# Mamba and FFN block on eight cores: the order of the semaphore waits in front of VectorE's drives

## Chip, cores and metric

The kernel runs on the eight cores of one Trainium2 chip. Each core works on four of the 32 rows of the input, and no core talks to another. The metric is the device time of the slowest core, in microseconds. Of the five engines, TensorE (PE in the profile; its weight loads are PEld) does the matrix products, VectorE (DVE) and GpSimd (POOL) elementwise work, ScalarE (ACT) activations and copies, SyncE (SP) issues the DMAs.

## What is computed

Cut to its core, for x of 32 x 512 x 256 (rows, steps of time, model width), all in f32:

```
xn = layernorm(x)
x1 = mamba(layernorm(xn) * g + b) + xn
ff = (silu(xn @ w_gate.T) * (xn @ w_up.T)) @ w_down.T        # 256 -> 768 -> 256
out = x + x1 + ff

mamba(v): xi, z = split(v @ W_in)                            # 512 channels each
          u = silu(causal_conv4(xi) + conv_b)
          dt, B, C = split(u @ W_xp)                         # 16, 16 and 16 columns
          delta = softplus(dt @ W_dt + dt_bias);  A = -exp(A_log)
          for every step t and each of the 16 states n:
              h[n] = exp(delta[t] * A[n]) * h[n] + (delta[t] * u[t]) * B[t, n]
              y[t] = sum over n of h[n] * C[t, n]
          return ((y + u * D_skip) * silu(z)) @ W_out
```

## The kernel before

**The recurrence.** For every row a core goes over 4 tiles of 128 channels and, in each, over 8 pairs of states: 32 steps a row, 128 in all. A step is this line of work, on tiles of 128 channels by 2 x 512 elements:

- the decay: ScalarE makes `exp(DELTA * negA)` with two activations (`decays`, L911), into a ring of four SBUF tiles (`decay`) or into one PSUM tile (`decay_p`);
- the drive: `delta * u` (called `du`) times the row of B (in `BC`). In 85 steps VectorE makes it into the one PSUM tile `drive` (`drives`, L1077), with its scan right behind or soon after. In 43 steps GpSimd makes it in the SBUF ring `h` (`pool_drive`, L1200);
- the scan: VectorE runs the recurrence over time as one `tensor_tensor_scan` (`scan`, L1107), into `h`;
- the weighing: GpSimd multiplies `h` by the row of C (`weigh`, L1187);
- the sum: TensorE transposes and adds `h` into the PSUM tile `y_du` (`add_step`, L700).

**Everything else** (layer norms, products, convolution, gates, FFN; `stage` on each engine) lies between the steps. Four tables say behind which step each stage stands on each engine, `STEP_KINDS` says who makes each drive and `DRIVE_SPOTS` at which scan it stands. Each engine runs its instructions in the order in which they are written. The next row's first stages lie in the steps of the row before. In every step VectorE has its scan, and between the scans its drives, the taps of the convolution (L994), the gates (L1010, L1042), statistics (L948, L954) and residual sums (L1049).

**What a drive on VectorE waits for.** Because `drive` is one tile, a drive must wait until the last scan that read it is done; this is a wait of VectorE for its own work (`scanned`, counted up by each scan). It must also wait for ScalarE's copy of `du` in PSUM (`du_copied`, one copy for each tile of 8 steps; the stage DUP, L861) and, in a row's first tile, for the DMA that brought the row of B (`bc_in`, one for each pair of states). The first two drives of all read other tiles (`du_made`, `spread_filled`), and the very first waits for two drained banks (`drained`) in place of a scan.

**How several waits of one instruction are compiled.** An instruction carries one wait itself. Of the waits that are written ahead of it, the first is the one that it carries. The others go into wait instructions of the engine's sequencer that stand ahead of it, up to two in each. They are named DVEq (the q is for the queue of the sequencer) and EVENT_SEMAPHORE in the trace, under the source line of a wait that they hold; in the kernel before L1072 is `dve.wait_ge(scanned, before_of[g] + 1)`.

The scan waits for its drive first, and then for other engines (from `scan`, cut):

```python
dve.wait_ge(drive_made, own_before[g] + 1)
...
dve.wait_ge(decay_made, g + 1)
if g >= H_RING:
    dve.wait_ge(summed, g - H_RING + 1)
```

Of the kernel before, what the change touches and what calls it, by code (L numbers as in the profile page):

```python
# [204 lines left out]
EARLY = 2  # L205
# [50 lines left out]
def mamba_ffn_rows(nc, x, vectors, w_in, w_xp, w_dt, w_out, w_gate, w_up, w_down, ident, rows_out, out):  # L256
# [5 lines left out]
    TT, KD, CT, HT = L // P, D // P, DI // P, HID // P  # L262
# [11 lines left out]
    def stages_of(engine):  # L274
        found = []
        for row, plan in enumerate(plans):
            for order, ((name, i), steps) in enumerate(plan.items()):
                step = steps[ENGINES.index(engine)]
                if step is not None:
                    found.append((STEPS * row + step, row, order, (name, i, row)))  # L280
        at = {}
        for step, _, _, stage in sorted(found):
            at.setdefault(min(max(int(step // 1), -1), NB * STEPS), []).append(stage)
        return at
# [37 lines left out]
    with ctx:  # L322
        def sb(name, shape, dt=F32):
            return ctx.enter_context(nc.sbuf_tensor(name, shape, dt))

        def ps(name, shape):
            return ctx.enter_context(nc.psum_tensor(name, shape, F32))

        def sem(name):
            return ctx.enter_context(nc.semaphore(name))  # L330
# [39 lines left out]
        BC = sb("BC", [P, BC_SLOTS, 4, L])  # L370
# [13 lines left out]
        def du(tile):  # L384

            return (XC if tile < 2 else YGT)[:, tile:tile + 1, :]
# [5 lines left out]
        y_du = ps("y_du", [P, 2, L])  # L392
        yT = y_du[:, 0, :]
        drive = ps("drive", [P, 2, L])
        decay_p = ps("decay_p", [P, 2, L])
        du_p = y_du[:, 1:2, :]
# [5 lines left out]
        eye_in, vectors_in = sem("eye_in"), sem("vectors_in")  # L402
# [13 lines left out]
        warm_tile_made, spread_filled, spread_made, edge_made = sem("warm_tile_made"), sem("spread_filled"), sem("spread_made"), sem("edge_made")  # L416
        bc_in = [sem(f"bc_in{n}") for n in range(BC_SLOTS)]
        du_made, du_copied, direct_made = sem("du_made"), sem("du_copied"), sem("direct_made")
# [25 lines left out]
        def bc_slot(row, pair):  # L444

            n = PAIRS * row + pair
            return n % BC_SLOTS, 16 * (n // BC_SLOTS + (pair >= EARLY))

        def wait_bc(eng, row, pair, part):

            if row == 0 and pair < EARLY:
                eng.wait_ge(spread_made, EARLY * part + pair + 1)
            else:
                n, arrivals = bc_slot(row, pair)
                eng.wait_ge(bc_in[n], arrivals)
# [93 lines left out]
        def _(pe):  # L549
            def open_bank(name, i, row):  # L550

                bank, n = fill_at[name, i, row]
                if n > 1:
                    pe.wait_ge(drained[bank], n - 1)
                return general[bank], filled[bank]
# [17 lines left out]
            def stage(name, i, row):  # L573
                if name in ("LN", "LN2"):

                    bank, done = open_bank(name, i, row)
                    for t in range(TT):
                        pe.wait_ge(xn_made if name == "LN" else xh_made, TT * row + t + 1)
# [86 lines left out]
                elif name == "SPREAD":  # L665

                    part, pair = divmod(i, EARLY)
# [35 lines left out]
                last.then_inc(summed, 1)  # L703

            for f in pe_stages.get(-1, []):
                if f == ("LN2", 0, 0):
                    pe.wait_ge(eye_in, 16)
                stage(*f)
            for b in range(NB):
                for s in range(STEPS):  # L710
                    for f in pe_stages.get(STEPS * b + s, []):
                        stage(*f)
                    add_step(b, s)
            for f in pe_stages.get(STEPS * NB, []):
                stage(*f)
# [224 lines left out]
        def _(dve):  # L940
# [110 lines left out]
            def drives(b, s):  # L1051
                tile, pair = divmod(s, PAIRS)
                g = STEPS * b + s
                if by_pool[g]:
                    return
                n, _ = bc_slot(b, pair)
                if g < EARLY:
                    dve.wait_ge(du_made, 1)
                    dve.wait_ge(spread_filled, g + 1)
                    du_from, b_from = du(0), (decay_p if g == 0 else y_du)[:, :, :]  # L1060
                else:
                    dve.wait_ge(du_copied, CT * b + tile + 1)
                    if tile == 0:
                        wait_bc(dve, b, pair, 0)
                    du_from, b_from = du_p[:, :, :], BC[:, n, 0:2, :]
                if in_sbuf[g]:
                    if g >= H_RING:
                        dve.wait_ge(summed, g - H_RING + 1)
                    elif g == H_RING - 1:
                        dve.wait_ge(spilled, 16)  # L1070
                elif before_of[g] >= 0:
                    dve.wait_ge(scanned, before_of[g] + 1)  # L1072
                else:
                    for n_spare, fills in enumerate(spare_fills):
                        dve.wait_ge(drained[BANKS + n_spare], fills)
                made = h[:, g % H_RING, :, :] if in_sbuf[g] else drive[:, :, :]
                nc.vector.tensor_tensor(made, du_from.to_broadcast([P, 2, L]), b_from, ALU.mult).then_inc(drive_made, 1)  # L1077

# [52 lines left out]
            for b in range(NB):  # L1131
                for s in range(STEPS):
                    g = STEPS * b + s + 1
                    if g == 1:
                        for ahead in drives_after[False].get(-1, []):
                            drives(*divmod(ahead, STEPS))
                    for ahead in drives_before[False].get(g - 1, []):
                        drives(*divmod(ahead, STEPS))
                    scan(b, s)
                    for ahead in drives_after[False].get(g - 1, []):  # L1140
                        drives(*divmod(ahead, STEPS))
                    if g == EDGE_STEP:
                        clear_edge()
                    if g == NB * STEPS:
                        weigh_last()
                    for f in dve_stages.get(STEPS * b + s, []):
                        stage(*f)
# [124 lines left out]
```

## Time and profile before

| | |
|---|---|
| median of 3 runs (lowest to highest) | 500.95 us (500.74 to 502.37) |
| the profiled execution | 502.75 us |
| its span on the slowest core, core 1 | 500.9 us |
| spans of the eight cores | 494.6 to 500.9 us |
| mean granted clock of TensorE | 0.98 and 0.96 of full speed on cores 0 and 1, 0.84 to 0.87 on cores 2 to 7 |
| busy on core 1 | DVE 93%, POOL 84%, PE 84%, ACT 73% of the span |

A span goes from a core's first to its last instruction. "Idle before" is the time in which an engine had nothing to run ahead of an instruction; only a gap of 150 ns or more gets the name of a releaser behind it. Times in the timeline are rounded to 10 ns, and an instruction's time reaches to the acknowledgement of its writes, so that the next one of its engine can start before it ends.

### The profile page before, as it was taken

To read this page: it belongs to the slowest core of one execution; us is meant where nothing else is said; L and a number is where in the kernel's file an instruction comes from. 1 tells how busy PE (TensorE), PEld (TensorE's weight loads), DVE (VectorE), ACT (ScalarE), POOL (GpSimd) and SP (SyncE) were. 2 spreads that over 40 slices of the span, in tenths; PEclk is the share of its full clock that TensorE was granted. 3 is DMA by queue.
4 is the path that set the end of the run, shared out by engine and by line. 5 is a ranking of instruction groups with operands and counts; after the bars stand their busy time and mean duration, and the time that the engine had idled before them with its cause. 6 is when DMAs were issued, how large, how long until landed. Compare 5 with 4: busy or idle time off the path is not lost. (4 is left out here: it accounts for less than half of the span.)

```text
span 500.9 us, 6316 instructions; the slowest of 8 cores (494.6 to 500.9 us)
## 1 busy us (share of the span) xinstructions
PE 420.8 (84%) x2184; PEld 299.5 (60%) x2184; DVE 464.3 (93%) x368; ACT 363.2 (73%) x542; POOL 422.9 (84%) x197
## 2 busy tenths in 40 slices
PE   7978958897989897798888979798887897978886
PEld 6335746575547874484457856557455785545774
DVE  4777999999989999999999999999999999999994
ACT  3689999598988487598949668768889733676330
POOL 2007998589899899969799999999999999999981
PEclk9999998899989898999999999989999988999999
DMA  7668301001498200101176400100388301000001
GB/s 188 201 169 307 135 0 42 1 2 43 101 271 282 103 21 1 43 2 42 21 272 266 177 22 22 43 1 0 64 262 283 127 22 54 10 1 1 1 0 42
DMA packets 16799, 45.63 MB, mean 91 GB/s; under 512 B 1264, under 2 KB 11376, under 8 KB 12928
## 3 DMA queue, kind: packets, MB, share of 16 engines
q1 hardware_dynamic: 16480, 44.98, 28.2%
q8 instruction: 17, 0.28, 0.2%
q10 hardware_dynamic: 288, 0.26, 0.2%
q14 instruction: 14, 0.11, 0.1%
HBM read 39.99 MB, written 5.24 MB: 90 GB/s over the span
## 5 line engine op out<-in xcount | busy, mean ns | idle before, releaser
L1187 POOL TENSOR_TENSOR h<-h,BC 128x1024 f32<-128x1024 f32 x128 | 299.8, 2365 | 52.7 <-ACT BC L835 31.3
L1107 DVE TENSOR_TENSOR_SCAN h<-decay,drive 128x1024 f32<-128x1024 f32 x83 | 188.8, 2275 | 1.2
L700 PE MATMUL y_du<-eye,h 128*128 128x128 f32 x1024 | 135.9, 281 | 20.8 <-POOL h L1187 12.0
L700 PEld LDWEIGHTS y_du<-eye,h 128*128 128x128 f32 x1024 | 120.6, 145 | 51.9 <-issue 25.2
L911 ACT ACTIVATE decay<-DELTA,negA 128x511 f32<-128x511 f32 x170 | 111.8, 711 | 1.7 <-DVE h L1107 1.6
L1077 DVE TENSOR_TENSOR drive<-y_du,BC 128x1024 f32<-128x1024 f32 x83 | 102.1, 1230 | 10.0 <-DMA BC<-rows_out 2.5
L1107 DVE TENSOR_TENSOR_SCAN h<-decay_p,h 128x1024 f32<-128x1024 f32 x43 | 98.0, 2279 | 0.4 <-ACT decay_p L911 0.3
L911 ACT ACTIVATE decay_p<-DELTA,negA 128x511 f32<-128x511 f32 x86 | 55.7, 681 | 23.4 <-DVE h L1107 22.7
L1200 POOL TENSOR_TENSOR h<-YGT,BC 128x1024 f32<-128x1024 f32 x23 | 54.6, 2374 | 7.7 <-PE y_du L700 7.7
L728 ACT ACT_TABLE_LOAD x46 | 59.0, 1283 | 2.5 <-PEq L1268 1.7
L561 PE MATMUL general<-XNT,W_u 128*128 128x512 f32 x96 | 47.4, 622 | 8.0 <-DVE HG L1010 4.9
L561 PE MATMUL general<-XNT,W_g 128*128 128x512 f32 x96 | 47.4, 624 | 5.5 <-DVE XHT L1049 3.1
L568 PE MATMUL general<-W_d,HG 128*128 128x256 f32 x192 | 45.3, 388 | 3.8 <-DVE HG L1010 2.6
L1200 POOL TENSOR_TENSOR h<-XC,BC 128x1024 f32<-128x1024 f32 x20 | 47.5, 2373 | 0.0
L568 PEld LDWEIGHTS general<-W_d,HG 128*128 128x128 f32 x192 | 36.3, 195 | 9.7 <-issue 3.6
L588 PE MATMUL general<-XHT,W_in 128*128 128x512 f32 x56 | 30.6, 690 | 6.8 <-DVE CPRE L994 4.3
L994 DVE SCALAR_TENSOR_TENSOR CPRE<-general,vecs,CPRE 128x511 f32<-128x511 f32 (+2 forms) x42 | 30.8, 744 | 5.9 <-ACT CPRE L785 4.9
L599 PE MATMUL general<-W_in,XHT 128*128 128x128 f32 x256 | 32.0, 280 | 2.9 <-DVE CPRE L994 2.1
L561 PEld LDWEIGHTS general<-XNT,W_u 128*128 128x128 f32 x96 | 17.1, 195 | 27.1 <-issue 13.5
L599 PEld LDWEIGHTS general<-W_in,XHT 128*128 128x128 f32 x256 | 30.1, 193 | 4.7 <-issue 4.5
L568 PE MATMUL general<-W_out,YGT 128*128 128x256 f32 x128 | 30.0, 381 | 0.3 <-ACT YGT L888 0.3
L561 PEld LDWEIGHTS general<-XNT,W_g 128*128 128x128 f32 x96 | 17.4, 197 | 21.3 <-issue 14.0
(101 smaller groups left out, 408.2 us busy)
## 6 DMA issues: line engine op xcount, KB each, us to landing
BC<-rows_out SPq DMA_DIRECT2D x30, 1024.0 KB, 6.4
XHT<-out SPq DMA_DIRECT2D x4, 512.0 KB, 3.8
out<-XHT SPq DMA_DIRECT2D x8, 256.0 KB, 2.2
CPRE<-x SPq DMA_DIRECT2D x3, 512.0 KB, 7.4
out<-CPRE SPq DMA_DIRECT2D x3, 512.0 KB, 3.0
W_in<-w_in SPq DMA_DIRECT2D x2, 512.0 KB, 9.6
rows_out<-xp_rows SPq DMA_DIRECT2D x8, 128.0 KB, 3.6
HG<-w_gate SPq DMA_DIRECT2D x1, 768.0 KB, 9.5
```

Of the source, the lines that this page charges most:

```text
L561: last = pe.matmul(bank[0:w.shape[-1], :], w, moving(c), start=(c == 0), stop=(c == tiles - 1))
L568: last = pe.matmul(bank[:, t * D:(t + 1) * D], moving(c)[:, (2 * half + t) * P:(2 * half + t + 1) * P], weight(c), start=(start and c == t ...
L588: last = pe.matmul(bank[:, :], W_in[:, c, i * P:(i + 1) * P], XHT[:, c, :], start=(c == 0), stop=(c == KD - 1))
L599: last = pe.matmul(bank[:, t * P:(t + 1) * P], XHT[:, c, t * P:(t + 1) * P], W_in[:, c, DI + i * P:DI + (i + 1) * P], start=(c == 0), stop ...
L700: last = pe.matmul(yT[:, t * P:(t + 1) * P], h[:, (STEPS * b + s) % H_RING, j, t * P:(t + 1) * P], eye[:, :], is_transpose=True, start=(pa ...
L728: act.preload_act_table_set(needed)
L911: last = nc.scalar.activation(place[:, j, 1:L], DELTA[:, tile, 1:L], ACT.Exp, scale=negA[:, tile, n:n + 1])
L994: nc.vector.scalar_tensor_tensor(out=CPRE[:, i, j:L], in0=bank[:, 0:L - j], scalar=taps[:, i, K - 1 - j:K - j], in1=CPRE[:, i, j:L], op0=A ...
L1077: nc.vector.tensor_tensor(made, du_from.to_broadcast([P, 2, L]), b_from, ALU.mult).then_inc(drive_made, 1)
L1107: nc.vector.tensor_tensor_scan(h[:, g % H_RING, :, :].rearrange("p a b -> p (a b)"), decayed.rearrange("p a b -> p (a b)"), driven.rearran ...
L1187: nc.gpsimd.tensor_tensor(hs, hs, BC[:, n, 2:2 + hs.shape[1], :], ALU.mult).then_inc(weighted, 1)
L1200: nc.gpsimd.tensor_tensor(h[:, g % H_RING, :, :], du(tile).to_broadcast([P, 2, L]), BC[:, n, 0:2, :], ALU.mult).then_inc(pool_drive_made, 1)
```

## The change

Two edits. In `drives` on VectorE the block with the wait for `scanned` is written ahead of the block with the others, and in the first tile of a row the wait for the row of B ahead of the one for the copy of `du`. On TensorE the wait for the identity matrix (`eye_in`) moves into the stage LN2 of row 0.

```diff
             def stage(name, i, row):
                 if name in ("LN", "LN2"):
 
+                    if name == "LN2" and row == 0:
+                        pe.wait_ge(eye_in, 16)
                     bank, done = open_bank(name, i, row)
...
             for f in pe_stages.get(-1, []):
-                if f == ("LN2", 0, 0):
-                    pe.wait_ge(eye_in, 16)
                 stage(*f)
...
                 n, _ = bc_slot(b, pair)
-                if g < EARLY:
-                    dve.wait_ge(du_made, 1)
-                    dve.wait_ge(spread_filled, g + 1)
-                    du_from, b_from = du(0), (decay_p if g == 0 else y_du)[:, :, :]
-                else:
-                    dve.wait_ge(du_copied, CT * b + tile + 1)
-                    if tile == 0:
-                        wait_bc(dve, b, pair, 0)
-                    du_from, b_from = du_p[:, :, :], BC[:, n, 0:2, :]
                 if in_sbuf[g]:
                     if g >= H_RING:
                         dve.wait_ge(summed, g - H_RING + 1)
...
                 else:
                     for n_spare, fills in enumerate(spare_fills):
                         dve.wait_ge(drained[BANKS + n_spare], fills)
+                if g < EARLY:
+                    dve.wait_ge(du_made, 1)
+                    dve.wait_ge(spread_filled, g + 1)
+                    du_from, b_from = du(0), (decay_p if g == 0 else y_du)[:, :, :]
+                else:
+                    if tile == 0:
+                        wait_bc(dve, b, pair, 0)
+                    dve.wait_ge(du_copied, CT * b + tile + 1)
+                    du_from, b_from = du_p[:, :, :], BC[:, n, 0:2, :]
                 made = h[:, g % H_RING, :, :] if in_sbuf[g] else drive[:, :, :]
                 nc.vector.tensor_tensor(made, du_from.to_broadcast([P, 2, L]), b_from, ALU.mult).then_inc(drive_made, 1)
```

**Where the waits stand.** The rows below are the compiled instructions with the semaphores that each waits for, in the order in which the waits stand in the program: those ahead of the last are in a wait instruction, the last is carried by the instruction named. (A scan is called SCALAR_TENSOR_TENSOR here.) VectorE before, steps 8 to 13 of the first row:

```order
L1107 SCALAR_TENSOR_TENSOR h<-decay,drive 128x1024 [waits summed,decay_made,drive_made]
L1077 TENSOR_TENSOR drive<-y_du,BC 128x1024 [waits scanned,du_copied]
L1107 SCALAR_TENSOR_TENSOR h<-decay,drive 128x1024 [waits summed,decay_made,drive_made]
L1077 TENSOR_TENSOR drive<-y_du,BC 128x1024 [waits scanned,du_copied]
L1107 SCALAR_TENSOR_TENSOR h<-decay_p,h 128x1024 [waits summed,decay_made,pool_drive_made]
```

VectorE now, the same place:

```order
L1107 SCALAR_TENSOR_TENSOR h<-decay,drive 128x1024 [waits summed,decay_made,drive_made]
L1077 TENSOR_TENSOR drive<-y_du,BC 128x1024 [waits du_copied,scanned]
L1107 SCALAR_TENSOR_TENSOR h<-decay,drive 128x1024 [waits summed,decay_made,drive_made]
L1077 TENSOR_TENSOR drive<-y_du,BC 128x1024 [waits du_copied,scanned]
L1107 SCALAR_TENSOR_TENSOR h<-decay_p,h 128x1024 [waits summed,decay_made,pool_drive_made]
```

No instruction has moved and none has come or gone; `scanned` and `du_copied` have changed places in each drive. In the first tile of a row three semaphores are waited for. VectorE around the first drives of row 0, as a difference:

```order
-L1077 TENSOR_TENSOR drive<-XC,y_du 128x1024 [waits scanned,spread_filled,du_made]
+L1077 TENSOR_TENSOR drive<-XC,y_du 128x1024 [waits spread_filled,du_made,scanned]
 L1107 SCALAR_TENSOR_TENSOR h<-decay,drive 128x1024 [waits decay_made,drive_made]
-L1077 TENSOR_TENSOR drive<-y_du,BC 128x1024 [waits scanned,bc_in2,du_copied]
+L1077 TENSOR_TENSOR drive<-y_du,BC 128x1024 [waits du_copied,bc_in2,scanned]
 L1107 SCALAR_TENSOR_TENSOR h<-decay,drive 128x1024 [waits decay_made,drive_made]
-L1077 TENSOR_TENSOR drive<-y_du,BC 128x1024 [waits scanned,bc_in3,du_copied]
+L1077 TENSOR_TENSOR drive<-y_du,BC 128x1024 [waits du_copied,bc_in3,scanned]
```

Here the wait instruction held `scanned` and `bc_in`; now it holds `du_copied` and `bc_in`, and the drive carries `scanned`. TensorE's first transposes (lines before, L579; the stage LN2 of row 0):

```order
L680 MATMUL y_du<-DELTA 128x128 x19
L579 MATMUL drive<-eye,XN 128x128 [waits xh_made,eye_in]
L579 MATMUL drive<-eye,XN 128x128 [waits xh_made] x7
L588 MATMUL general<-XHT,W_in 128x512 [waits drained3,xi_weights_in]
```

TensorE now (the same transposes are L581):

```order
L682 MATMUL y_du<-DELTA 128x128 x19
L581 MATMUL drive<-eye,XN 128x128 [waits xh_made,eye_in]
L581 MATMUL drive<-eye,XN 128x128 [waits xh_made] x3
L581 MATMUL drive<-eye,XN 128x128 [waits xh_made,eye_in]
L581 MATMUL drive<-eye,XN 128x128 [waits xh_made] x3
L590 MATMUL general<-XHT,W_in 128x512 [waits drained3,xi_weights_in]
```

TensorE has one wait instruction more, ahead of the fifth transpose. ScalarE, GpSimd and SyncE have the same program as before.

## Rows read from the trace of the kernel before

**Rows 1.** The page: span, and busy time of each engine
```profile
span 500.9 us, 6316 instructions; the slowest of 8 cores (494.6 to 500.9 us)
PE 420.8 (84%) x2184; PEld 299.5 (60%) x2184; DVE 464.3 (93%) x368; ACT 363.2 (73%) x542; POOL 422.9 (84%) x197
```
**Rows 2.** Busy time of each engine by stretch, core 1
```profile
core 1: us, PE busy (x) PEld busy (x) DVE busy (x) ACT busy (x) POOL busy (x), PEclk, DMA share, GB/s
122.00:148.20 26.20, 21.08 (x81) 11.12 (x80) 23.56 (x18) 25.96 (x32) 23.73 (x12) 0.93 0.59 170
148.20:256.00 107.80, 93.28 (x499) 67.30 (x497) 105.36 (x81) 81.99 (x127) 95.80 (x44) 0.97 0.24 73
256.00:319.00 63.00, 54.65 (x321) 42.78 (x319) 61.32 (x46) 47.71 (x83) 63.00 (x30) 1.00 0.37 140
```
**Rows 3.** VectorE's groups on core 1: busy, mean ns | idle before
```profile
L1107 DVE TENSOR_TENSOR_SCAN h<-decay,drive 128x1024 f32<-128x1024 f32 x83 | 188.8, 2275 | 1.2
L1077 DVE TENSOR_TENSOR drive<-y_du,BC 128x1024 f32<-128x1024 f32 x83 | 102.1, 1230 | 10.0 <-DMA BC<-rows_out 2.5 <-DVE h L1107 0.5 <-ACT y_du L861 0.3
```
**Rows 4.** VectorE's timeline on core 1, 106 to 117 us
```profile
106.53 2.28 DVE L1107 TENSOR_TENSOR_SCAN h<-decay_p,h 128x1024 f32<-128x1024 f32 x1
108.73 2.26 DVE L1107 TENSOR_TENSOR_SCAN h<-decay,drive 128x1024 f32<-128x1024 f32 x1
111.09 1.23 DVE L1077 TENSOR_TENSOR drive<-y_du,BC 128x1024 f32<-128x1024 f32 x1
112.36 2.29 DVE L1107 TENSOR_TENSOR_SCAN h<-decay,drive 128x1024 f32<-128x1024 f32 x1
```
**Rows 5.** The same, 267 to 275 us, first tile of the third row
```profile
267.90 2.26 DVE L1107 TENSOR_TENSOR_SCAN h<-decay,drive 128x1024 f32<-128x1024 f32 x1
270.29 1.23 DVE L1077 TENSOR_TENSOR drive<-y_du,BC 128x1024 f32<-128x1024 f32 x1
```
**Rows 6.** The chain that ended last, 462 to 468 us: start, us, what
```profile
464.23 0.03 issue
464.26 0.02 DVEq L1072
464.28 0.04 issue
464.32 1.25 DVE drive L1077
465.57 0.02 issue
```
**Rows 7.** The wait instruction of line 1072 on core 1
```profile
L1072 DVEq EVENT_SEMAPHORE  x84: 21/21/2435, 34.6 to 487.0; - x84
```
**Rows 8.** VectorE's timeline, the drives and gate behind a named wait
```profile
48.14 1.23 DVE L1077 TENSOR_TENSOR drive<-y_du,BC 128x1024 f32<-128x1024 f32 x1 [2.52 <-DMA BC<-rows_out]
...
128.12 1.23 DVE L1077 TENSOR_TENSOR drive<-y_du,BC 128x1024 f32<-128x1024 f32 x1 [0.46 <-DVE h L1107]
...
148.13 0.69 DVE L1010 TENSOR_TENSOR HG<-general,HG 128x512 f32<-128x512 f32 x1 [2.04 <-PE general L561]
...
242.35 1.23 DVE L1077 TENSOR_TENSOR drive<-y_du,BC 128x1024 f32<-128x1024 f32 x1 [0.33 <-ACT y_du L861]
```
**Rows 9.** VectorE's timeline around 318 us
```profile
317.67 1.23 DVE L1077 TENSOR_TENSOR drive<-y_du,BC 128x1024 f32<-128x1024 f32 x1
318.99 2.29 DVE L1107 TENSOR_TENSOR_SCAN h<-decay_p,h 128x1024 f32<-128x1024 f32 x1
```
**Rows 10.** Busy time by stretch on core 6, and a VectorE wait there
```profile
122.00:148.20 26.20, 25.79 (x97) 15.22 (x97) 25.04 (x20) 24.98 (x32) 24.05 (x11) 0.81 0.67 176
256.00:345.00 89.00, 87.39 (x425) 66.00 (x424) 86.28 (x66) 65.69 (x109) 88.21 (x41) 0.81 0.30 89
...
432.56 2.29 DVE L1107 TENSOR_TENSOR_SCAN h<-decay,drive 128x1024 f32<-128x1024 f32 x1 [0.94 <-PE y_du L700]
```
**Rows 11.** TensorE's timeline on core 1, start of the program
```profile
11.11 3.62 PE L588 MATMUL general<-XHT,W_in 128*128 128x512 f32 x4 [1.11 <-DMA W_in<-w_in]
```

## The prediction

> **What bounds the kernel now.** I read the page first: VectorE is busy for 464.3 of 500.9 us, GpSimd and TensorE for 84% [rows 1]. The reader is to see that VectorE has little else to do than run. The busy time by stretch says the same from 148 to 256 us (105.36 of 107.80 us), but shows two stretches in which another engine is as full: ScalarE from 122 to 148 us (25.96 of 26.20) and GpSimd from 256 to 319 us (63.00 of 63.00) [rows 2]. Then I read VectorE's groups. The drives of this change have 10.0 us of idle time ahead of them, of which only 3.3 us have a named releaser; 6.7 us lie in gaps too short to be named. The scans on PSUM decays have 1.2 us [rows 3]. Those 6.7 us are the subject of the change.
>
> **What a gap is made of.** The timeline shows three kinds of neighbours on VectorE. The scan at 108.73 waits for nothing that its predecessor makes, and starts 0.08 us before that one ends (106.53 + 2.28 = 108.81). The drive at 111.09 waits for the scan ahead of it, which ended at 110.99: a gap of 0.10. The scan at 112.36 waits for the drive ahead of it, which ended at 112.32: a gap of 0.04 [rows 4]. Both of the last two wait for VectorE's own work. They differ in where the wait stands: `drive_made` is the first wait written for a scan, so the scan carries it; `scanned` is the last one written for a drive, so it stands in the wait instruction of the sequencer, of line 1072. There are 84 of these [rows 7]. The chain that ended last has the pieces: from scan to drive 0.03 of issue, 0.02 of the wait instruction and 0.04 of issue, in sum 0.09; from drive to scan 0.02 [rows 6]. In a row's first tile the wait instruction holds two semaphores, and the gap is 0.13 (267.90 + 2.26 = 270.16 to 270.29) [rows 5].
>
> **The sum on core 1, drives.** Counted over the timeline of core 1, the 83 drives of the group fall into 41 with a gap of about 0.104 us, 18 with 0.134 us, 3 with a named wait and 21 that have another instruction between them and their scan and no gap. The check: 41 x 0.104 + 18 x 0.134 = 6.7 us, the unnamed part of the 10.0 [rows 3]. The change lets the drive carry `scanned`, and `du_copied` and `bc_in`, which are nearly always there long before, go through the sequencer while the scan runs. I take it that the gap becomes that of a scan behind its drive, which averages 0.035 us over the 32 such scans (1.2 us of idle time in that group, [rows 3]). So one drive gains 0.07 us (41 of them) or 0.10 us (18 of them).
>
> - Up to 48.2 us nothing comes of it. Three drives gain 0.3 us there (two of these 59 and the second drive of all), but the drive at 48.14 waits 2.52 us for its row of B by DMA [rows 8], and that DMA doesn't wait for them.
> - Behind 48.2 us, 41 x 0.069 + 16 x 0.099 = 4.4 us.
> - The drive at 128.12 has a gap of 0.46 us behind its own scan, though its other wait was over [rows 8]. I read that as a late start of the sequencer after the wait instruction, which the carried wait would cover: 0.43 us more, 4.8 in all.
> - The drive at 242.35 waits 0.33 us for ScalarE's copy [rows 8]. It gains nothing, and since that wait now stands in the wait instruction, it may lose 0.07.
>
> **What is lost again, core 1.** From 122 to 148.2 us the gate at 148.13 waits 2.04 us for a product of TensorE [rows 8] in a stretch that ScalarE fills [rows 2]. What VectorE gains there (0.43 + 0.07) makes that wait longer: -0.5 us. From 256 to 319 us GpSimd has no idle time. At 318.99 a scan that could start 0.08 us before the drive ahead of it ends (317.67 + 1.23 = 318.90) starts 0.09 us after it [rows 9]: by its waits it hung on GpSimd's drive there. The ten gaps between 256 and 319 us are 6 x 0.07 + 4 x 0.10 = 0.8 us, and go into that wait: -0.8 us. There remain 4.8 - 0.5 - 0.8 = 3.5 us.
>
> **The other cores.** The metric is the slowest core, and core 6 has a span of 500.8 us in the same execution, with a granted clock of TensorE of 0.81, where core 1 has 0.93 to 1.00. TensorE is busy there for 25.79 of 26.20 us and for 87.39 of 89.00 in the two full stretches [rows 10]; these are the stretches that I gave up above. But it also has a scan at 432.56 that waits 0.94 us for TensorE's sum, which core 1 doesn't name [rows 10]. About 1.0 us of the gain lies between 345 us and that point. TensorE's order hangs on VectorE's scans too, so I let half of it go: 3.0 us for core 6. Between the two I take **3.2 us**. The profiled execution took 502.75 us with a span of 500.9, and would become 499.5; the median of the runs shown is 1.8 us below it, and becomes 500.95 - 3.2 = **497.7 us**.
>
> **The other edit** costs nothing. TensorE has one more wait instruction in its first transposes, for something that came long before, some 0.02 to 0.10 us by the gaps above. Behind those transposes TensorE waits 1.11 us for the input weights by DMA [rows 11]. Without that cover it would be 0.1 us, in a stretch that still ends in the DMA wait at 48.14.
>
> **A rule against it.** The rows show that two VectorE instructions with a wait between them stand 0.12 to 0.18 us further apart than two without one, and that it matters who holds the wait [rows 4, 6]. The Trainium skill, page "VectorE: DVE Perf Modes", section "The DRAIN you can't avoid", measures that a semaphore after each of a chain of copies costs nothing extra, since the next operation waits for the pipeline anyway; the table of the page advises to minimise the number of operations, not of semaphores. By that rule the sum would be 0 and the time 500.95 us; this case's trace disagrees already for the wait alone.
>
> **Rivals.**
>
> - *The gap stays.* A drive that waits in VectorE's queue is released no sooner than by the wait instruction, because what costs the 0.10 us is the time from a scan's end to the semaphore. For it: no row shows a drive that carries `scanned`, and a drive is another operation than a scan. Against it: the path from drive to scan takes 0.02 to 0.04 with the same kind of semaphore [rows 4, 6]. Time: 500.95 us.
> - *The gain goes to the neighbours.* GpSimd has 422.9 us of work, and cores 2 to 7 have a slow TensorE. If the stretches that hang on them are wider than the two that I gave up, say all from 256 to 450 us as on core 6, 1.3 us more are lost (16 drives): 500.95 - 1.9 = 499.0 us; with half of the rest gone as well, 500.0.
> - *All of it arrives.* If GpSimd's and ScalarE's full stretches slide forward with VectorE, 4.8 us arrive, with the early ones 5.1: 495.9 us.
> - *Slower: the copy of `du` comes last.* At the first drive of a tile, ScalarE's copy starts only when the last drive of the tile before is done. Where it comes last, as at 242.35, the change puts it in the wait instruction and adds 0.07 us, and holds up the sequencer for what stands behind. There are 15 such drives: 15 x 0.07 = 1.05 us, 502.0 us if the scan's wait gains nothing. It decides against the change only if `du_copied` comes last about as often as `scanned` does; the named waits have it once [rows 3].
>
> **How the numbers follow.** My forecast, between 496.6 and 498.8 us, has 0.66; all of it arrives 0.10; the gain goes to the neighbours 0.11; the gap stays 0.09; slower 0.04. The time is that of the forecast, 497.7. The range leaves out the slower case, the unchanged one and the worst of the neighbours: **496.0 to 499.7 us**. A measurement of this kernel tells about 0.3% from no change, 1.5 us: faster (under 499.45) are the forecast, all of it, and two thirds of the neighbours' case, 0.83; same 0.13; slower 0.04.
>
> **What the new profile would show.** The wait instruction of line 1072 is gone, and one of the line of the wait for the copy of `du` stands in its place, passed during the scan. The idle time of the drives falls from 10.0 to about 5 us, and in the timeline the drive starts 0.04 us after its scan, in the first tile too. The drive of 128.12 loses its 0.46. The gate of 148.13 waits longer than 2.04 us, and the scan of 318.99 gets a named wait of about 1 us for GpSimd's drive. I am wrong if the gaps of 0.10 stay, if VectorE's named waits grow by 3 us or more, or if ScalarE's copy is named ahead of many first drives.

## The result and the profile after

| | before | after |
|---|---|---|
| median of 5 runs | 502.37 us (500.74 to 502.64) | 499.31 us (498.86 to 500.94) |
| ratio, after to before | | 0.9943, 95% interval 0.9922 to 0.9965 |
| profiled execution, and its span on the slowest core | 502.75, 500.9 us | 499.87, 498.0 us |

The kernel is faster by 0.57%, 2.9 us. The slowest core of the new profile is core 2, with a mean granted clock of TensorE of 0.86; its span was 499.4 us before.

The page of after, span and busy time (it answers to [rows 1]):

```profile
span 498.0 us, 6317 instructions; the slowest of 8 cores (492.5 to 498.0 us)
PE 455.8 (92%) x2184; PEld 328.1 (66%) x2184; DVE 465.0 (93%) x368; ACT 363.2 (73%) x542; POOL 423.1 (85%) x197
```

The same instructions and one wait instruction more (6317 for 6316). TensorE's longer busy time is that of a core with a lower clock: on core 2 it was 453.6 us before. VectorE's busy time is what it was; only its gaps have changed. Its groups after, core 2 (to [rows 3]), and under them the drives of core 2 before:

```profile
L1107 DVE TENSOR_TENSOR_SCAN h<-decay,drive 128x1024 f32<-128x1024 f32 x83 | 188.9, 2276 | 1.5 <-ACT decay L911 0.4
L1077 DVE TENSOR_TENSOR drive<-y_du,BC 128x1024 f32<-128x1024 f32 x83 | 102.1, 1230 | 5.8 <-DMA BC<-rows_out 3.2 <-ACT y_du L861 0.5
```
```profile
L1077 DVE TENSOR_TENSOR drive<-y_du,BC 128x1024 f32<-128x1024 f32 x83 | 102.1, 1230 | 8.5 <-DMA BC<-rows_out 1.0 <-DVE h L1107 0.5 <-ACT y_du L861 0.3
```

Without the named waits the idle time ahead of the drives was 6.7 us and is 2.1. The timeline of after has the same pair of instructions as [rows 4], and the first tile of the third row as [rows 5]:

```profile
107.47 2.26 DVE L1107 TENSOR_TENSOR_SCAN h<-decay,drive 128x1024 f32<-128x1024 f32 x1
109.76 1.23 DVE L1077 TENSOR_TENSOR drive<-y_du,BC 128x1024 f32<-128x1024 f32 x1
111.03 2.29 DVE L1107 TENSOR_TENSOR_SCAN h<-decay,drive 128x1024 f32<-128x1024 f32 x1
...
264.31 2.26 DVE L1107 TENSOR_TENSOR_SCAN h<-decay,drive 128x1024 f32<-128x1024 f32 x1
266.61 1.23 DVE L1077 TENSOR_TENSOR drive<-y_du,BC 128x1024 f32<-128x1024 f32 x1
```

107.47 + 2.26 = 109.73, and the drive starts at 109.76: 0.03 us where it was 0.10. 264.31 + 2.26 = 266.57 to 266.61: 0.04 where it was 0.13. The chain shows what is gone (to [rows 6]), and the new wait instruction is the one for the copy of `du` (to [rows 7]):

```profile
458.34 2.21 DVE h L1107
460.54 0.02 issue
460.57 1.25 DVE drive L1077
461.81 0.02 issue
461.83 2.30 DVE h L1107
```
```profile
L1074 DVEq EVENT_SEMAPHORE  x83: 21/21/5442, 37.1 to 480.7; - x83
```

Between scan and drive there is now 0.02 of issue, as between drive and scan, in place of 0.03, 0.02 of the wait instruction and 0.04. Of the places in [rows 8] and [rows 9], VectorE's timeline of core 2 has:

```profile
126.16 1.23 DVE L1077 TENSOR_TENSOR drive<-y_du,BC 128x1024 f32<-128x1024 f32 x1
...
238.91 1.23 DVE L1077 TENSOR_TENSOR drive<-y_du,BC 128x1024 f32<-128x1024 f32 x1 [0.53 <-ACT y_du L861]
...
274.20 0.69 DVE L1042 TENSOR_TENSOR YGT<-y_du,Z 128x512 f32<-128x512 f32 x1 [0.57 <-PE y_du L702]
...
294.35 2.29 DVE L1107 TENSOR_TENSOR_SCAN h<-decay_p,h 128x1024 f32<-128x1024 f32 x1 [0.69 <-ACT decay_p L911]
...
316.44 2.29 DVE L1107 TENSOR_TENSOR_SCAN h<-decay_p,h 128x1024 f32<-128x1024 f32 x1 [0.45 <-POOL h L1200]
```

The drive of step 25 (126.16) has lost its wait of 0.46 us. The one of step 56 (238.91) waits longer for ScalarE's copy, 0.53 for 0.33. Core 2's named waits of VectorE (us in total, times, longest), first for the gates between 122 and 148 us and then for everything between 256 and 345 us, were before:

```profile
DVE HG L1010 <- PE general L561: 0.5, 2, 0.3
...
DVE h L1107 <- ACT decay_p L911: 0.6, 1, 0.6
DVE YGT L1042 <- PE y_du L700: 0.2, 1, 0.2
```

and are now:

```profile
DVE HG L1010 <- PE general L561: 1.0, 3, 0.4
...
DVE h L1107 <- ACT decay_p L911: 0.7, 1, 0.7
DVE YGT L1042 <- PE y_du L702: 0.6, 1, 0.6
DVE h L1107 <- POOL h L1200: 0.4, 1, 0.4
DVE XHT L1049 <- PE general L568: 0.2, 1, 0.2
```

The gates' waits for products have grown from 0.5 to 1.0 us, and the waits from 256 to 345 us from 0.8 to 1.9.

One long wait has nothing to do with the change. At the very end of the program VectorE waits for a product of TensorE (`XHT`, L1049): 3.73 us on core 2 before, 4.55 us on core 2 after. In both profiles it is 3.73 us on every core whose granted clock is 0.96 to 1.00 there, and 4.54 to 4.55 us on every core at 0.78 to 0.81.

**Where the time went, by steps.** From the timelines of all eight cores of each profile I took the time from one scan's start to another's. The table has the median of the eight cores, in us. "Shrink" is by how much the gaps ahead of the drives between the two steps became smaller, less the growth at step 56.

| steps | about, us | shrink | before | after |
|---|---|---|---|---|
| 4 to 22 | 49 to 118 | 0.8 | 68.64 | 68.05 |
| 22 to 30 | 118 to 147 | 0.6 | 30.51 | 30.43 |
| 30 to 58 | 147 to 253 | 0.9 | 102.84 | 102.08 |
| 58 to 94 | 253 to 379 | 1.1 | 127.12 | 127.05 |
| 94 to 112 | 379 to 437 | 0.9 | 58.44 | 57.56 |
| 112 to 127 | 437 to 488 | 0.5 | 50.95 | 50.46 |

From step 94 on the shrink arrives to the last tenth, and from 30 to 58 0.76 of 0.9 us do. Of the 1.7 us in the two full stretches 0.15 arrive. The first row is rough: its cores lie between 67.0 and 70.1 us. The row of steps 58 to 94 depends on the clock too; the experiments below split it.

### The profile page after: what moved, and what is told of

Read it like the earlier page. It is cut to its first block and busy times, and to the rows that moved or that the text cites. A ratio compares the mean times of both kernels' runs of the same rounds, so it can differ in the third digit from the quotient of the medians.

```text
span 498.0 us, 6317 instructions; the slowest of 8 cores (492.5 to 498.0 us)
## 1 busy us (share of the span) xinstructions
PE 455.8 (92%) x2184; PEld 328.1 (66%) x2184; DVE 465.0 (93%) x368; ACT 363.2 (73%) x542; POOL 423.1 (85%) x197
## 5 line engine op out<-in xcount | busy, mean ns | idle before, releaser
L702 PEld LDWEIGHTS y_du<-eye,h 128*128 128x128 f32 x1024 | 132.8, 154 | 45.2 <-issue 26.9
L702 PE MATMUL y_du<-eye,h 128*128 128x128 f32 x1024 | 148.0, 299 | 13.3 <-POOL h L1187 8.2
L561 PE MATMUL general<-XNT,W_u 128*128 128x512 f32 x96 | 52.3, 679 | 2.8 <-DVE HG L1010 2.2
L568 PE MATMUL general<-W_d,HG 128*128 128x256 f32 x192 | 50.7, 422 | 1.8 <-DVE HG L1010 1.2
L561 PE MATMUL general<-XNT,W_g 128*128 128x512 f32 x96 | 50.5, 659 | 0.3 <-ACT DELTA L846 0.2
L568 PEld LDWEIGHTS general<-W_d,HG 128*128 128x128 f32 x192 | 39.8, 213 | 9.2 <-issue 2.4
L601 PE MATMUL general<-W_in,XHT 128*128 128x128 f32 x256 | 35.4, 301 | 0.6 <-ACT HG L721 0.5
L601 PEld LDWEIGHTS general<-W_in,XHT 128*128 128x128 f32 x256 | 34.0, 215 | 2.0 <-issue 1.9
L561 PEld LDWEIGHTS general<-XNT,W_u 128*128 128x128 f32 x96 | 18.9, 214 | 23.6 <-issue 16.2
L568 PE MATMUL general<-W_out,YGT 128*128 128x256 f32 x128 | 33.5, 414 | 0.2 <-ACT YGT L888 0.2
```

Of the source, the lines that this page charges most:

```text
L561: last = pe.matmul(bank[0:w.shape[-1], :], w, moving(c), start=(c == 0), stop=(c == tiles - 1))
L568: last = pe.matmul(bank[:, t * D:(t + 1) * D], moving(c)[:, (2 * half + t) * P:(2 * half + t + 1) * P], weight(c), start=(start and c == t ...
L601: last = pe.matmul(bank[:, t * P:(t + 1) * P], XHT[:, c, t * P:(t + 1) * P], W_in[:, c, DI + i * P:DI + (i + 1) * P], start=(c == 0), stop ...
L702: last = pe.matmul(yT[:, t * P:(t + 1) * P], h[:, (STEPS * b + s) % H_RING, j, t * P:(t + 1) * P], eye[:, :], is_transpose=True, start=(pa ...
```

## The experiments

Ten runs; each ratio is against the kernel before on the same chip.

| run | what | ratio (95% interval) |
|---|---|---|
| full_only | carried in the full stretches alone | 0.9994 (0.9983 to 1.0004) |
| rest_only | carried everywhere else | 0.9950 (0.9935 to 0.9965) |
| vector_only | VectorE's edit alone (`bc_in` and `du_copied` keep their order) | 0.9951 (0.9932 to 0.9970) |
| tensor_only | TensorE's edit alone | 1.0003 (0.9993 to 1.0012) |
| scan_swapped | the mirror image in the scans | 1.0038 (1.0024 to 1.0052) |
| more_waits | one more wait instruction | 1.0080 (1.0058 to 1.0101) |
| own_wait | a wait for the predecessor, carried | 1.0074 (1.0060 to 1.0089) |
| own_wait_apart | the same in the wait instruction | timed once, 510.57 us |
| copy_first | the copy's wait carried at step 56 | timed once, 501.13 us |
| more_swaps | the kernel after, with swaps on other engines too | 0.9936 (0.9916 to 0.9956) |

**Half the change, twice: full_only and rest_only.** Ahead of the waits of the kernel before (rest_only has `not (...)`), and the later wait left out where this one stands:

```diff
+                carries_scan = 23 <= g <= 30 or 60 <= g <= 95
+                if carries_scan and before_of[g] >= 0:
+                    dve.wait_ge(scanned, before_of[g] + 1)
                 if g < EARLY:
```

> The kernel before, with the scan's wait carried only by the drives of steps 23 to 30 and 60 to 95, that is in the stretches (122 to 148 and 256 to 381 us) in which ScalarE, GpSimd or TensorE is as full as VectorE. 17 of these drives stand right behind their scan; by the rows of before their gaps shrink by 1.7 us in sum (0.43 of it at step 25). My theory: those stretches take it back, at the most 0.5 us arrives, ratio to before 0.999 to 1.000. Rival, every gap arrives alike (2.9 of 4.8 us, 0.6): 1.0 us, ratio 0.998. Rival, a full stretch takes nothing: 1.7 us, ratio 0.9966. On one core, from the scan of step 58 to that of step 94 (126.3 to 127.1 us in the kernels before and after): mine as before, the last rival 1.2 us less.

> The complement: the scan's wait carried by all the other drives, not by those of steps 23 to 30 and 60 to 95. My theory: the whole gain of the change comes, 2.7 to 3.2 us, ratio to before 0.994. Rival, every gap arrives alike: 0.65 of it, 1.9 us, ratio 0.996. The gap of 0.46 us at the drive of step 25 stays, the other gaps outside the left-out steps are 0.035 us.

Measured: 502.56 us against 502.63 for full_only, -0.3 us by the ratio (-0.9 to +0.2), and -2.5 us for rest_only (-3.3 to -1.8), which is all that VectorE's whole edit gave in the same comparison. The 1.0 and 1.7 us that the two rivals foretold for full_only lie outside its interval, the 1.0 by 0.1 us only. The interval of rest_only holds the 1.9 us of its rival as well as my 2.7. What decides between them is the table of steps: if every gap arrived alike, the rows from step 94 on could not arrive in full and the full stretches at a tenth. The gaps of full_only did shrink, that of step 25 among them (VectorE's timeline, core 3; the lines have moved by four):

```profile
124.04 2.29 DVE L1111 TENSOR_TENSOR_SCAN h<-decay,drive 128x1024 f32<-128x1024 f32 x1
126.36 1.23 DVE L1081 TENSOR_TENSOR drive<-y_du,BC 128x1024 f32<-128x1024 f32 x1
```

In rest_only, core 3, the same drive kept its long gap:

```profile
122.80 2.29 DVE L1111 TENSOR_TENSOR_SCAN h<-decay,drive 128x1024 f32<-128x1024 f32 x1
125.57 1.23 DVE L1081 TENSOR_TENSOR drive<-y_du,BC 128x1024 f32<-128x1024 f32 x1 [0.48 <-DVE h L1111]
```

The kernel is no slower for these 0.44 us than vector_only. The time from step 58 to 94, which I wanted to compare, says nothing as a median over the cores: it was 127.1 us before and after, 126.9 in full_only, but 126.2 in rest_only and 126.0 in vector_only. It goes with the clock that each core happened to get, so only cores of one clock can be compared. I took the cores of the kernels in which these drives carry `scanned` (after, vector_only, full_only, copy_first) and of those in which they don't (before, rest_only, tensor_only), by TensorE's granted clock in this stretch. The table has medians in us:

| steps | about, us | shrink | clock 0.81 to 0.83: not carried, carried | clock 0.99: not carried, carried |
|---|---|---|---|---|
| 58 to 78 | 249 to 316 | 0.8 | 67.11, 67.19 (16 and 10 cores) | 66.27, 66.28 (8 and 15 cores) |
| 78 to 94 | 316 to 376 | 0.3 | 60.02, 59.86 | 59.87, 59.59 |

Up to 316 us nothing of 0.8 us arrives at either clock. Behind that, all of 0.3 us arrives at the high clock and about half at the low one. For full_only alone, steps 58 to 94 take 126.94 to 127.01 us at the low clock where before has 127.10 to 127.16, and 125.85 to 126.02 at 0.99 where before has 126.11 and 126.26: 0.1 to 0.3 us less. The rival of a full stretch that takes nothing wanted 1.2 us less, my theory no change.

**Each edit alone: vector_only and tensor_only.**

> VectorE's edit alone; TensorE's wait for the identity matrix stays as before. My theory: as the kernel after, ratio to before 0.994 (0.992 to 0.9965), and the first product on TensorE still waits for the weights by DMA. Rival, the edit on TensorE costs or gives time: a ratio that differs from 0.994 by more than 0.002.

> TensorE's edit alone, VectorE as before. My theory: nothing, ratio 0.999 to 1.001; the first product still waits some 1 us for the weights by DMA. Rival, the edit moves the prologue: a ratio outside of 0.998 to 1.002.

Both ratios are as expected. The wait for the weights, which both texts expected, is a matter of the core. TensorE's timeline at the start, core 1 of tensor_only:

```profile
8.73 1.64 PE L581 MATMUL drive<-eye,XN 128*128 128x128 f32 x8 [1.51 <-DVE XN L983]
10.90 3.64 PE L590 MATMUL general<-XHT,W_in 128*128 128x512 f32 x4 [0.53 <-ACT XHT L776]
```

and core 0 of vector_only, without the edit:

```profile
8.88 1.64 PE L579 MATMUL drive<-eye,XN 128*128 128x128 f32 x8 [1.33 <-DVE XN L983]
11.05 3.22 PE L588 MATMUL general<-XHT,W_in 128*128 128x512 f32 x4 [0.52 <-ACT XHT L776]
```

The eight transposes take 1.64 us in both, and the product follows 2.17 us after their start in both. The fifth, behind the added wait instruction, starts 0.16 us after the fourth in both. But my cover was not there: on these cores the weights had come, and the product waited for ScalarE's work on the transposes instead. The DMA is named on cores 0, 5 and 6 of tensor_only (0.52 to 1.24 us) and on two cores of the kernel before. So the added wait instruction cost nothing where it was not covered.

**The mirror image: scan_swapped.**

```diff
-                else:
+                elif g < H_RING:
                     dve.wait_ge(drive_made, own_before[g] + 1)
...
+                if not by_pool[g] and g >= H_RING:
+                    dve.wait_ge(drive_made, own_before[g] + 1)
                 if g < STEPS * NB - 1:
```

> The kernel before with the mirror image of the change in the scans: from step 5 on a scan behind VectorE's own drive carries decay_made, and its wait for the drive stands in the wait instruction, beside summed. My theory, the holder of the last wait decides for every pair of VectorE instructions: the gaps from drive to scan (some 30, 0.035 us before) become 0.134 us, +3.0 us on VectorE, of which 1.5 to 3 us arrive, ratio to before 1.003 to 1.006. Rival, 0.035 is a property of a scan behind a drive and not of the holder: gaps and ratio as before.

Measured: 31 or 32 of the scans behind a drive now stand 0.13 us behind it, on every core. On core 7:

```profile
110.80 1.23 DVE L1077 TENSOR_TENSOR drive<-y_du,BC 128x1024 f32<-128x1024 f32 x1
112.17 2.29 DVE L1109 TENSOR_TENSOR_SCAN h<-decay,drive 128x1024 f32<-128x1024 f32 x1
```

110.80 + 1.23 = 112.03 to 112.17. The gap belongs to the holder of the wait, not to the pair of operations. Of 3.0 us on VectorE 1.9 arrived (1.2 to 2.6).

**More of the suspected cost: more_waits.**

```diff
                 elif before_of[g] >= 0:
-                    dve.wait_ge(scanned, before_of[g] + 1)
+                    if g >= STEPS or tile:
+                        if tile:
+                            dve.wait_ge(vectors_in, 16)
+                        dve.wait_ge(scanned, before_of[g] + 1)
+                        dve.wait_ge(norm_bias_made, 3)
+                    else:
+                        dve.wait_ge(scanned, before_of[g] + 1)
```

> The kernel before with two more waits, for semaphores that were reached long ago, in front of the drives, so that behind the wait instruction with the scan's wait one more wait instruction has to pass (from step 8 on; one more wait in a row's first tile). Nothing is left out. My theory, the path behind the scan's wait is paid on VectorE: gaps grow from 0.10 or 0.13 us to about 0.24, +0.13 us at each of 55 drives, 7 us in sum, and nearly all of it arrives as VectorE then is the bound everywhere: 5.5 to 7 us, ratio 1.011 to 1.014. Rival, conversion of 0.6 as in the change: 4.3 us, ratio 1.0085. Rival, satisfied waits cost nothing: 1.000.

Measured: 57 gaps of 0.20 us on every core, not 0.24. Core 5:

```profile
106.72 2.26 DVE L1113 TENSOR_TENSOR_SCAN h<-decay,drive 128x1024 f32<-128x1024 f32 x1
109.18 1.23 DVE L1083 TENSOR_TENSOR drive<-y_du,BC 128x1024 f32<-128x1024 f32 x1 [0.20 <-DVE h L1113]
```

In the trace the scan's wait stands alone in its wait instruction (21 ns), and behind it passes the second one, with two semaphores that are long past (50 ns):

```profile
L1075 DVEq EVENT_SEMAPHORE  x78: 21/21/21, 61.0 to 488.0; - x78
L1076 DVEq EVENT_SEMAPHORE  x78: 50/50/50, 61.1 to 488.0; - x78
```

So a second wait instruction costs 0.10 us behind one that holds the scan's wait alone (0.20 for 0.104), and the sum on VectorE is not 7 us. The 57 gaps are 11.5 us, and the same drives had 41 x 0.104 + 14 x 0.134 + 0.46 + 0.33 = 6.9 us before: 4.6 us more. Of them 4.0 arrived (2.9 to 5.1), a share of 0.9. I had expected 5.5 to 7 us and missed: my price was too high, my share about right. The rival's 4.3 us lies in the interval, but with the same price that was too high; its share of 0.6 would give 2.8 us of the 4.6, just below the interval. Satisfied waits that cost nothing are ruled out.

**A wait for the predecessor where none was: own_wait and own_wait_apart.** At the scans of GpSimd's drives that stand behind a drive, as the first wait of `scan` (own_wait) or the last one (own_wait_apart):

```diff
+                if behind_drive:
+                    dve.wait_ge(drive_made, own)
                 if by_pool[g]:
                     dve.wait_ge(pool_drive_made, pool_before[g] + 1)
```

> The kernel before, with one wait more at the 39 scans of GpSimd's drives that stand right behind a drive of VectorE: they also wait for that drive, of which they need nothing, and carry that wait. My theory: a wait for the predecessor costs 0.12 us even when it is carried, so these scans start 0.035 us behind the drive instead of 0.09 ahead of its end; +4.9 us on VectorE, of which 0.6 to 0.8 arrives, 3 to 4 us, ratio 1.006 to 1.008. Rival, by the rule that a semaphore between operations costs nothing as the next one waits for the pipeline anyway: gaps and ratio as before.

> As the run with the wait of 39 scans for the drive ahead, but with that wait in the wait instruction, beside decay_made. My theory: gaps of 0.134 us there, as where a wait instruction holds two semaphores. Rival, only a drive behind a scan pays for the wait instruction: 0.035 us as carried.

In own_wait, core 2, the scan starts 0.03 us behind the drive (104.36 + 1.22 = 105.58); before, it started 0.09 ahead of its end:

```profile
104.36 1.22 DVE L1080 TENSOR_TENSOR drive<-y_du,BC 128x1024 f32<-128x1024 f32 x1
105.61 2.29 DVE L1115 TENSOR_TENSOR_SCAN h<-decay_p,h 128x1024 f32<-128x1024 f32 x1
```

In own_wait_apart, core 5, the same scan starts 0.12 us behind the drive by the rounded times (106.12 to 106.24). The 39 such gaps are 0.132 us in the mean on every core:

```profile
104.89 1.23 DVE L1080 TENSOR_TENSOR drive<-y_du,BC 128x1024 f32<-128x1024 f32 x1
106.24 2.29 DVE L1115 TENSOR_TENSOR_SCAN h<-decay_p,h 128x1024 f32<-128x1024 f32 x1
```

The first took 506.45 us against 502.69, +3.7 us (3.0 to 4.5) of 4.9; the second, timed once, 510.57. The page "VectorE: DVE Perf Modes" of the Trainium skill, section "The DRAIN you can't avoid", measures for a chain of eight `tensor_copy` that a semaphore after each costs nothing extra. These instructions do not follow that: a wait for the predecessor cost 0.12 us each when carried, and 0.22 us in the wait instruction.

**The copy of du: copy_first.** The kernel after, with `du_copied` ahead of `scanned` at step 56 alone.

> The kernel after, but the drive of step 56, which waits last for ScalarE's copy of du, carries that wait again, and scanned stands in the wait instruction. My theory, who holds the last wait decides and 0.07 us is the price: its gap falls from 0.53 us to 0.46. Rival, the growth from 0.33 to 0.53 comes only from a VectorE that is earlier: it stays 0.53.

Core 0:

```profile
239.28 1.23 DVE L1081 TENSOR_TENSOR drive<-y_du,BC 128x1024 f32<-128x1024 f32 x1 [0.46 <-ACT y_du L862]
```

0.46, and 0.46 to 0.47 on all cores, for 0.53 to 0.55 on all cores of after. So of the growth by 0.20 at this drive 0.07 is the holder, and 0.13 is VectorE that comes earlier to a ScalarE that doesn't: ScalarE has no idle time ahead of the copy, which starts right behind a long activation on `HG` (timeline of ScalarE, core 0 of copy_first; the same on all cores of before and after):

```profile
235.99 2.77 ACT L883 ACTIVATE HG<-HG 128x3072 f32<-128x3072 f32 x1
238.66 0.58 ACT L862 ACTIVATE y_du<-YGT 128x512 f32<-128x512 f32 x1
```

**Swaps on other engines: more_swaps.** On top of the kernel after, four reorderings like this one on ScalarE:

```diff
                     n = CT * row + i
-                    act.wait_ge(du_made, n + 1)
                     act.wait_ge(drive_made, own_before[PAIRS * n])
+                    act.wait_ge(du_made, n + 1)
```

> The kernel after with the same kind of swap on other engines: ScalarE's copy of du carries the wait for the drive, its activations of the convolution's input carry the wait for the product, TensorE's first sum of a tile carries the wait for the gate, GpSimd's drives carry the wait for the sum. My theory: each saves 0.03 to 0.1 us where that wait comes last, off VectorE's path at most places, so 0 to 0.7 us better than the kernel after, ratio to before 0.9925 to 0.994. Rival, the full stretches hang on these waits: 1.5 us or more better, ratio 0.991 or less.

498.43 us, a ratio of 0.9936 where the kernel after has 0.9943 and vector_only 0.9951, each with an interval of 0.002 to either side: not told apart from no effect. The wait of step 56 for ScalarE's copy stayed at 0.54 us, so the copy there doesn't hang on the wait that I swapped, which agrees with a ScalarE that is busy until then. more_swaps has the lowest ratio of all, but I can't claim that it beats the kernel after.

## Why the prediction was right, and where its steps were off

- **The gap ahead of a drive** becomes that of a scan behind its drive. Right: 60 or 61 gaps of 0.035 us in the mean on each core, where there had been 41 of 0.104 and 19 or 20 of 0.134. The mirror image and own_wait_apart show that the holder of the last wait sets it.
- **Step 25.** Its 0.46 us went, and came back in rest_only. What delays the sequencer there stays open. It was 0.46 to 0.48 on every core of the kernels whose drive there doesn't carry `scanned` and that have as many VectorE instructions ahead of it as the kernel before. It was not there when more_waits, own_wait and own_wait_apart put further wait instructions ahead of it: the gap is 0.20 and 0.104 there. That speaks for something that hangs on the place in the program, but no run tells what.
- **What is lost in the full stretches.** Right in kind and in size. On core 1 I gave up 0.5 us from 122 to 148 us and 0.8 us from 256 to 319 us. Measured, 0.07 of 0.6 us arrives at steps 22 to 30, and nothing of 0.8 us at steps 58 to 78, which end at 316 us. So my border was about right; behind it 0.3 us arrives at the high clock and 0.16 us at the low one. full_only agrees: its 1.7 us of gaps bring 0.3 us at the most likely. What I let go for core 6 as well, half of 1.0 us between 345 us and 432 us, was not borne out: from step 94 on everything arrives.
- **Where the lost part shows** was wrong in detail. I expected a named wait of about 1 us at the scan of 318.99 for GpSimd's drive, and it has 0.45. Ahead of it stand waits for TensorE (0.57) and ScalarE (0.69). On core 2 the named waits of this stretch grew from 0.8 to 1.9 us, by the 1.1 of the table. Of GpSimd's hold only the 0.45 us is visible; the rest of the loss shows at other releasers. The gate at 148 us grew only as a group, from 0.5 us in two waits to 1.0 us in three on core 2; the 2.04 us of core 1 before had no like in core 2.
- **A sign of being wrong that did appear.** I had named 3 us or more of growth in VectorE's named waits. Summed over the whole program, they grew on core 2 from 22.1 to 25.5 us, by 3.4 us. But 2.2 us of that is the early wait for the row of B, which goes from 0.8 to 2.5 us between the cores of before that name it, and 1.0 us is the clock at the end of the program. Over the eight cores the median grew from 22.5 to 23.3 us.
- **The copy of du last.** It cost 0.07 at one drive of each core, as the row had it. The slower rival had its mechanism right; its count is one, where it took fifteen.
- **TensorE's edit.** No effect was right, the reason was not: the cover by the DMA was missing on five of the eight cores of tensor_only, and the wait instruction cost nothing without it.
- **The number.** -3.2 us was forecast, -2.9 (-3.9 to -1.8) measured. That -3.2 is so close is in part luck: it was taken between 3.5 and 3.0 us for two cores, and the interval is 2 us wide. The time of 497.7 was 1.6 us too low, and 499.31 lies only 0.4 us inside the range. The three runs that I had of the kernel before had a median of 500.95, and five had 502.37; the profiled execution, 502.75, which I set aside, was nearer to the usual. 502.37 - 3.2 would have given 499.2. The range also leaves out, by 0.1 us and without saying so, the rival in which all of it arrives (495.9).

## What to carry to other kernels

Where an instruction waits for several semaphores, find out which comes last in the steady state, and write the waits so that the instruction itself carries that one; those that are long past can go through the sequencer, and a wait for the predecessor that is for nothing should go, since even carried it cost 0.12 us here. Before counting gaps, look for stretches in which a second engine is as full: what was gained there did not arrive here. Compare single stretches between cores of the same granted clock only: in this kernel the clock moves steps 58 to 94, 127 us, by 1 us, and what follows the start of the last step's scan from 12.5 to 13.6 us. The first of these alone is as large as all the gaps that the change closed there. Measure a base more than three times before forecasting an absolute time to half a per cent.

## What the runs showed of the hardware that was not expected

- Between two VectorE instructions: the next starts 0.08 to 0.09 us ahead of the reported end of the one before without a wait, 0.035 behind it with a carried wait, 0.104 behind with one semaphore in the wait instruction, 0.13 with two, and 0.20 where a second wait instruction stands behind the one with the scan's wait. The means were the same to 2 ns on all cores. The 0.035 and the 0.13 were seen for drives and scans alike, the 0.104 and 0.20 for drives only.
- A wait instruction with one semaphore takes 21 ns on VectorE when its wait is over, and one with two takes 50 ns. That is the 0.03 us between the gaps of 0.104 and 0.134.
- Of what VectorE gained or lost, these parts arrived: 2.9 of 4.8 us in the change (1.8 to 3.9), 4.0 of 4.6 in more_waits (2.9 to 5.1), 3.7 of 4.9 in own_wait (3.0 to 4.5), 1.9 of 3.0 in scan_swapped (1.2 to 2.6). The shares of 0.6, 0.9, 0.8 and 0.6 overlap in their intervals, so it isn't shown that a slower VectorE costs a larger share than a faster one brings.
